# A graph network's one-hot compare: partition numbers from SBUF as a scalar operand instead of from PSUM as a tensor

**Profiler page.** One profiled execution on the slowest core, in us unless ns is written; L12 is line 12 of the kernel. 1 busy time (PEld: TensorE's weight loads), 2 busy tenths in 40 slices (PEclk: granted clock), 3 DMA queues, 4 the chain that ended last, 5 costly groups with the idle time before them and its releaser, 6 DMA issues.

```text
span 4649.0 us, 118999 instructions
## 1 busy us (share of the span) xinstructions
PE 4389.3 (94%) x40243; PEld 3934.1 (85%) x40243; DVE 3742.9 (81%) x5932; ACT 1925.2 (41%) x4489; POOL 3397.8 (73%) x3573
## 2 busy tenths in 40 slices
PE   7999999699999989999979999998999997999997
PEld 6999999588888878888868888887888886888886
DVE  8787876488888768888868888877888886888886
ACT  3555555244444434444434444433444443444443
POOL 5777777477777767777767777776777776777776
PEclk8999999799999989999989999998999998999998
DMA  4444444244444334444424444433444443444443
GB/s 107 116 119 116 120 115 120 70 110 110 110 120 111 106 82 113 110 110 114 116 73 118 111 111 110 112 98 93 117 113 110 112 118 73 118 112 110 110 111 82
DMA packets 339907, 500.51 MB, mean 108 GB/s; under 512 B 135898, under 2 KB 289308, under 8 KB 339880
## 3 DMA queue, kind: packets, MB, share of 16 engines
q1 hardware_dynamic: 189566, 436.55, 31.5%
q0 software_dynamic: 113920, 58.55, 8.7%
q10 hardware_dynamic: 36394, 5.07, 0.7%
HBM read 437.75 MB, written 62.13 MB: 108 GB/s over the span
## 4 chain that ended last, share of the span: by engine, by line
PE 45%; POOL 27%; issue 14%; DVE 7%; DMA 5%; ACT 1%; POOLq 0%; DVEq 0%; ACTq 0%
POOL xg L487 26%; PE g_ps L1205 20%; PE cand_ps L1189 8%; PE slot_bank L1239 5%; DMA xg<-node_table,idx_now 5%; PE eh_ps L1171 4%; PE slot_bank L1222 4%; PE eh_ps L1189 3%; DVE xm L875 2%; PE cand_ps L1123 1%; DVE pick L851 1%; PE slot_bank L1249 1%; DVE xg L899 1%; PE slot_bank L1242 1%; ACT xs_in L610 0%
## 5 line engine op out<-in xcount | busy, mean ns | idle before, releaser
L487 POOL DMA_INDIRECT xg<-node_table,idx_now x3410 | 3250.0, 953 | 1150.5 <-issue 1117.7
L1205 PE MATMUL g_ps<-xm,eh 128*128 128x224 f32 x9672 | 2208.8, 365 | 43.8 <-DVE xm L875 43.8
L628 ACT COPY g_sb<-g_ps 128x448 f32<-128x448 f32 (+1 forms) x2604 | 1335.1, 525 | 1591.8 <-PE g_ps L1205 1586.2
L1205 PEld LDWEIGHTS g_ps<-xm,eh 128*128 128x128 f32 x9672 | 1756.3, 193 | 200.7 <-ACT g_sb L628 79.1
L875 DVE TENSOR_TENSOR xm<-xg,mask_bank 128x1344 f32<-128x1344 f32 x744 | 1239.4, 1666 | 197.4 <-DMA xg<-node_table,idx_now 187.0
L1189 PE MATMUL cand_ps<-h_parts,pick 128*128 128x416 f32 (+1 forms) x3224 | 834.6, 385 | 16.6 <-DVE pick L851 14.1
L899 DVE TENSOR_REDUCE xg<-kept 128x64 f32<-128x832 f32 (+1 forms) x744 | 732.1, 984 | 25.6
L894 DVE TENSOR_TENSOR kept<-cand_ps,chunk_mask 128x416 f32<-128x416 f32 x806 | 457.6, 586 | 346.5 <-PE cand_ps L1189 324.0
L1189 PEld LDWEIGHTS cand_ps<-h_parts,pick 128*128 128x128 f32 x3224 | 600.1, 195 | 30.0 <-issue 17.5
L1189 PE MATMUL eh_ps<-h_parts,pick 128*128 128x416 f32 (+1 forms) x2480 | 561.8, 369 | 22.8 <-DVE h_parts L840 22.8
L1239 PE MATMUL slot_bank<-g_sb,w_sb 128*32 128x182 f32 x11904 | 497.5, 319 | 3.1 <-ACT g_sb L628 3.1
(11 more groups left out here) (143 smaller groups left out, 1695.4 us busy)
## 6 DMA issues: line engine op xcount, KB each, us to landing
eh<-eh_rows SPq DMA_DIRECT2D x311, 832.0 KB
lo_now<-lo_rows SPq DMA_DIRECT2D x374, 256.0 KB
xg<-node_table,idx_now POOLq DMA_INDIRECT x3410
eh_rows<-eh SPq DMA_DIRECT2D x63, 832.0 KB, 4.0
attr<-attr_t SPq DMA_DIRECT2D x63, 214.5 KB
slot_rows<-slot_sb ACTq DMA_DIRECT2D x186, 22.8 KB
node_table<-mh SPq DMA_DIRECT2D x42, 64.0 KB
agg<-slot_rows,row_idx POOLq DMA_INDIRECT x150, 2.4
```

What stands on the lines that cost most here:

```text
L487: pool.indirect_dma_start(xg[u][:, t, :], None, table, bass.IndirectOffsetOnAxis(ap=idx_now[u][:, t:t + 1], axis=0))\
L628: nc.scalar.copy(g_sb[:, :, t:t + k, :], g_ps[q % G_BANKS][:, 0:k * TC].rearrange("k (t i r) -> k i t r", i=D, r=SLOTS))\
L1205: last = nc.tensor.matmul(g_ps[q % G_BANKS][:, (t % 2) * TC:(t % 2 + 1) * TC], eh[u][:, t * K:(t + 1) * K], xm[u][:, t, :, :].rearrange("p ...
```

**Timings so far.**

| what | value |
|---|---|
| median of three runs | 4643.5 us (4641.3 to 4650.8) |
| time of the profiled execution | 4650.8 us |
| its span | 4649.0 us |
| TensorE matmul busy | 4389.3 us (94%) |
| VectorE busy | 3742.9 us (81%) |
| ScalarE busy | 1925.2 us (41%) |
| GpSimd busy | 3397.8 us (73%) |
| mean granted TensorE clock | 0.957 |
| chain of waits, by engine | PE 45%, POOL 27%, issue 14%, DVE 7%, DMA 5% |

**Computes.**

```python
h = relu(layernorm(x)); out = relu(h @ lin0_w.T + lin0_b); h = out
eh = relu(e_feat @ en1_w.T + en1_b)                       # (E, 128)
w_e = (eh @ en2_w.T + en2_b).reshape(-1, 32, 32)          # one matrix per edge
for _ in range(6):
    msg = einsum('ei,eio->eo', out[src], w_e)             # gather by src
    agg = segment_sum(msg, dst, n_nodes) + conv_bias      # dst is sorted
    h = gru_cell(relu(agg), h, ...); out = h
return x + h
```

**Change tried.** The compare reads the partition number from the SBUF column `part_f` as a per-partition scalar operand (`tensor_scalar`) and no longer as a broadcast PSUM tensor (`tensor_tensor`). The PSUM column and the one copy that filled it are gone. Types, shapes and values stay.

```diff
-        part_ps = mask_bank[:, 2 * ROWS:2 * ROWS + 1]
...
             link(nc.vector.tensor_copy(conv_sb[:, :], conv_ps))
-            link(nc.vector.tensor_copy(part_ps, part_f[:, :]))
             dve.sem_inc(spread_read, 1)
...
             def picks(n, u, loads):

                 dve.wait_ge(lo_in[u], loads)
-                nc.vector.tensor_tensor(pick[u][:, :, :], lo_now[u][:, :, :],
-                                        part_ps.unsqueeze(2).broadcast_to([P, 2, NPE * P]), ALU.is_equal)\
+                nc.vector.tensor_scalar(pick[u][:, :, :], lo_now[u][:, :, :], part_f[:, :], None, ALU.is_equal)\
                     .then_inc(pick_ready, 1)
```

**Outcome.** The edit cost 1.3% of the run time.

The changed kernel took 4704.3 us (median of four runs, 4698.9 to 4707.2), beside 4645.2 us for the kernel before in the runs timed with it: a ratio of 1.0128, 95% interval 1.0113 to 1.0143, 59 us slower. The profiled execution has a span of 4698.0 us (before 4649.0 us) and a granted TensorE clock of 0.954 (before 0.957).

A forecast was written before the change was run, and what follows sets the result against it. The prediction took GpSimd's gathers to pace the batches, with TensorE about as close. It summed 4643.5 + 65 (held gathers) - 15 (shorter compare) = 4693 us, range 4630 to 4730, chance of slower 0.70.

The forecast's parts named there:

- What bounds the kernel: GpSimd's 3410 gathers with gaps fill about 4266 of 4649 us, next to no slack within a step; TensorE about as close.
- How fast the compare becomes: VectorE's compare of 1024 elements, without its PSUM operand, falls from 1211 ns to about 0.7 us.
- What a shorter compare gives: Some 190 us less VectorE work, nearly all off the path; 15 us credited where compare or select ends a wait.
- How a compare holds a gather: Gather touches SBUF once, about 0.13 us after start, held until VectorE ends: mean 0.2 us, 73 us over 372 batches.
- What reached the end: Of 73 us of gather delay, 65 us expected to reach the kernel's end, less the 15 us credit.
- The strongest way to the other side: Compares mostly fall between gathers' accesses, or TensorE paces more than GpSimd: about 25 us back, 4618 us; chance faster 0.17.

The follow-up runs named there:

- A compare of 0.68 us that leaves the gathers alone: Kernel before, its compare covering only 2 x 256 of the 2 x 512 columns, partition number still from PSUM: 4635.9 us, ratio 0.9993.

**Why the prediction was right, and where one step of it missed.**

The main cause of the 59 us: the compare now runs at the fast rate that VectorE gives a one-source operation from SBUF to SBUF (748 ns in the median for 1024 elements; at the single rate 1405 ns for 1152), and while it runs, a gather that GpSimd is issuing is held until it ends. GpSimd had no slack to take that up. Its gathers were 59 us longer in all, 3309 against 3250 us, and the kernel took 4704.3 instead of 4645.2 us. With the compare kept at its single rate, by result rows that lie 129 numbers apart, the kernel took 4648.1 beside 4639.9 us and the gathers fell back to 947 ns each.

- **What bounds the kernel.** The prediction held that GpSimd, with 3410 gathers of 0.95 us and gaps of 0.30 us, fills the steps, with TensorE about as close. The traces bear out the first: within steps two to six of the changed kernel GpSimd never idled beyond its gap. Nothing was hidden behind TensorE either: with both sources of the compare in SBUF the gathers were 208 us longer and the kernel 212 us. How much slack TensorE has no run measured. In the first step, which fetches ten tiles a batch and has other VectorE work, nothing was lost (860.8 us before, 858.3 us after): the row search of VectorE had held gathers there already, and all that the gathers took above 0.946 us each grew only from 17.6 to 20.7 us. Each later step had 11 to 13 us of delay where it had had about 1 us at most, and grew by 8 to 14 us.
- **How fast the compare becomes.** Forecast about 0.7 us from 581 ns for 806 elements; measured 0.75 us in the median and 0.785 in the mean, because 90 of the compares took over 0.80 us.
- **What a shorter compare gives.** A credit of 15 us was too large. A compare of 0.68 us that leaves the gathers alone took 198 us out of VectorE and made the kernel 4 us faster, 0.07% with an interval from 0.16% faster to 0.03% slower.
- **How a compare holds a gather: the step that missed.** The prediction had the gather touch SBUF once, 0.13 us after its start, so that 0.7 of 1.25 us, 56% of the compares, would meet it, for 0.35 us each: 73 us. In fact there are two such moments, about 0.13 and 0.84 us after the start, worked out from where held gathers end. 347 of 374 compares (93%) held a gather, but for only 0.205 us each: 71.1 us. By luck the two errors cancel in the product. At the second moment only a compare that had begun early enough holds, 0.12 to 0.466 us after the gather's start. One that began later, 0.475 to 0.671 us after it, let the gather pass and was long itself, all 89 of them.
- **What reached the end.** The forecast took 65 of 73 us and subtracted 15, a sum of 50 us. Measured were 71 us of delay at compares. 13 of them fell in the first step, where the row search at the same time held gathers for 10 us less (8 against 18 us) and no time was lost. 58 fell in the later steps, where other delays of 4 us went away, and these steps were 52 us longer in the profiled executions. These executions differ by 49 us, the medians by 59 us. The forecast sum came near because the credit that didn't come and this unforeseen relief are of like size, which is luck too.
- **The strongest way to the other side**, compares that fall between the gathers' accesses, didn't occur: only 27 of 374 compares passed without holding a gather.

The Trainium skill, "SBUF — State Buffer", section "SBUF: two separate sides", says that a VectorE operation in a 2-port mode locks GpSimd out of a shared pair of ports, and that one with two SBUF inputs does so only against a GpSimd operation that reads SBUF. The traces agree: the fast compare held gathers at both moments (194 and 152 times), the one with two SBUF sources at the first alone (353 times and never at the second, where 173 gathers passed beside it undelayed, 63 of them with the compare 0.4 us or more under way). That the first moment is the read of the indices and the second a write is an inference from this; no run measured it.

The same section says that whichever operation starts first keeps the pair for its whole length. For the gather the trace doesn't agree: compares that began up to 0.466 us after it ran in their usual 0.75 us and held it. The gather came first only against those that began from 0.475 us on, and held them until about 0.71 us after its start, not until its end at 0.95 us.

**What to carry to other kernels.**

Before an operand of VectorE is moved from PSUM to SBUF, or an operation is given a form that runs at the fast rate, ask whether GpSimd is issuing indirect DMAs beside it and whether it has slack. The gaps of its queue tell: if none is longer than the usual one, it has none. The chain's shares don't: the changed kernel had GpSimd at 39%, the same compare with its scalar from PSUM at 18%, with nearly the same time (4704.3 and 4693.4 us). Look for gathers longer than the usual one beside an existing fast or two-source operation. One such row shows that there is a hold, but not at how many moments; the prediction took one row for the whole rule. A microsecond saved on an engine with slack was worth 0.02 us here (4 of 198, not told from none), a microsecond of delay on the engine that paces was worth about one (gathers 208 us longer, kernel 212).

**What the runs showed of the hardware that was not expected.**

- An indirect DMA on GpSimd of 0.95 us has two moments at which VectorE can hold it, 0.13 and 0.84 us after its start. A fast one-source operation from SBUF to SBUF holds it at both, one with two SBUF sources only at the first, and neither a single-rate one-source operation (398 and 405 gathers at these moments beside it, none held) nor one with its second source in PSUM (350 and 332, none held) at either.
- The hold goes the other way too: 90 of the fast compares took more than 0.80 us instead of 0.75, up to 0.985 us. 89 of them are the compares that began 0.475 to 0.671 us after a gather's start, and by and large the earlier in that stretch one began, the longer it took. With the scalar from PSUM it was the same (101 compares over 0.80 us). None of those at the single rate varied by more than 12 ns (1396 to 1408 ns).
